# Expert down products in three fp32r passes, their weights split beforehand by ScalarE and GpSimd, and the turnings of the hidden units moved

### What does this kernel compute?

```python
def L1_ffn(x, gate_w, w1, w2, shared_w1, shared_w2):       # x: (4, 256, 256)
    xf = x.reshape(-1, 256)
    shared_out = silu_and_mul(xf @ shared_w1.T) @ shared_w2.T      # hidden 352
    probs = softmax(xf @ gate_w.T)                                 # 16 experts
    routing_weights, selected = top_k(probs, 6)
    combine = zeros((T, 16)).at[arange(T)[:, None], selected].add(routing_weights)
    act = silu_and_mul(einsum('th,eoh->teo', xf, w1))              # hidden 176 each
    moe_out = einsum('te,tei,ehi->th', combine, act, w2)
    return moe_out + shared_out

x = x + L0_attn(layernorm(x)); x = x + L0_ffn(layernorm(x))
x = x + L1_attn(layernorm(x)); return x + L1_ffn(layernorm(x))
```

### What was edited?

Each chunk's down product becomes three fp32r passes: high activations with high weights, low activations with high weights, high activations with low weights. ScalarE copies the down weights, two chunks at a time (`down_halves`, 13 parts), into a rounded high copy `down_high`; GpSimd subtracts it from the weights and leaves the rest in `fuse_low` (`down_low`). `down_high` lies where attention's buffers lay, so its parts wait for the attention steps that read them. ScalarE's copy of a turned group is now rounded to fp32r, and VectorE subtracts it from PSUM for the low part (`turned_low`). Groups 0 to 4 are turned one unit sooner and copied one unit sooner; group 5 is turned right behind unit 17, and group 6 between the sums of groups 4 and 5.

```diff
+DOWN_PARTS = [(c, min(c + 2, -(-18 * 176 // 128))) for c in range(0, -(-18 * 176 // 128), 2)]
...
+    down_high = sb("down_high", [128, 4 * SEQ + 2 * 1024 + 8 * (D + 1) + 3 * 4 * KEYS], R32)
+    HMTP = sb("HMTP", [128, 5, 512], R32)
...
-    HMT = [QT[:, :, :].rearrange("p f n -> p (f n)")[:, i * 512:(i + 1) * 512] for i in range(2)]
+    HMT = [[HMTP[:, 2 * n + i, :] for i in range(2)] for n in range(2)]
...
     def moe_down(c):
-        return moe_down_place[:, c * D:(c + 1) * D]
+        o = MOE_N + c * D
+        return down_high[:, c * D:(c + 1) * D], fuse_low[:, o:o + D]
+
+    def down_part(i):
+        a, b = DOWN_PARTS[i]
+        o = MOE_N + a * D
+        return moe_down_place[:, a * D:b * D], down_high[:, a * D:b * D], fuse_low[:, o:o + (b - a) * D]
...
         def moe_turn(g):
             e.wait_ge(*at("moeh", group_unit(g)))
             if g >= 2:
-                e.wait_ge(*at("hmt", g - 2))
+                e.wait_ge(*at("hmtlo", g - 2))
...
         def moe_sum(g, part=slice(0, 4)):
             e.wait_ge(*at("hmt", g))
+            e.wait_ge(*at("hmtlo", g))
             e.wait_ge(*at("x4"))
             for i, c in list(enumerate(GROUP_CHUNKS[g]))[part]:
-                e.wait_ge(*at(f"w_moed{min(c // 8, 2)}"))
+                e.wait_ge(*at("dh", c // 2))
+                e.wait_ge(*at("dl", c // 2))
                 n = LAST_CHUNK if c == MOE_CHUNKS - 1 else 128
-                p = x.matmul(bank[2][:, 0:256], HMT[g % 2][0:n, i * 128:i * 128 + 128], moe_down(c)[0:n, :], start=c == 0,
-                             stop=c == MOE_CHUNKS - 1, skip_group_check=True)
+                for k, (a, b) in enumerate(((0, 0), (1, 0), (0, 1))):
+                    p = x.matmul(bank[2][:, 0:256], HMT[a][g % 2][0:n, i * 128:i * 128 + 128], moe_down(c)[b][0:n, :],
+                                 start=c == 0 and k == 0, stop=c == MOE_CHUNKS - 1 and k == 2, skip_group_check=True)
...
         turned_to = summed_to = 0
         for u in range(UNITS):
             moe_up(u)
-            while group_unit(turned_to) <= u - 2:
+            if u == UNITS - 1:
                 moe_turn(turned_to)
                 turned_to += 1
             while summed_to < turned_to and group_unit(summed_to) <= u - 4:
                 moe_sum(summed_to)
                 summed_to += 1
-
-        while summed_to < GROUPS:
-            moe_sum(summed_to, slice(0, 2))
-            if turned_to < GROUPS:
+            while group_unit(turned_to) <= u - 1 and turned_to < GROUPS - 2:
                 moe_turn(turned_to)
                 turned_to += 1
-            moe_sum(summed_to, slice(2, 4))
-            summed_to += 1
+
+        moe_sum(GROUPS - 3)
+        moe_turn(GROUPS - 1)
+        moe_sum(GROUPS - 2)
+        moe_sum(GROUPS - 1)
...
+        def down_halves(i):
+
+            a, b = DOWN_PARTS[i]
+            e.wait_ge(*at(f"w_moed{min((b - 1) // 8, 2)}"))
+            e.wait_ge(*at("score", 3))
+            if b > 4:
+                e.wait_ge(*at("latq", 1))
+            if b > 12:
+                e.wait_ge(*at("l1o", 7))
+            if b > 20:
+                e.wait_ge(*at("l1t", 7))
+            of, high, _ = down_part(i)
+            x.copy(high, of).then_inc(*mark("dh", i))
...
         turn_copy(1, 1, small("nw")[:, 2:3])
+        down_halves(0)
         ffn_silu(1, 0)
+        down_halves(1)
         ffn_silu(1, 1)
...
             l1_shares(j)
+        for i in range(2, 5):
+            down_halves(i)
         e.wait_ge(*at("nb", 4, 0))
...
         x.copy(HT[:, :, 0:TILE], v).then_inc(*mark("ht4"))
+        down_halves(5)
...
         for u in range(UNITS):
-            while group_unit(copied) <= u - 3:
+            while group_unit(copied) <= u - 2 and copied < GROUPS - 2:
                 moe_turned(copied)
                 copied += 1
             moe_silu(u)
+            if u >= 1 and u + 5 < len(DOWN_PARTS):
+                down_halves(u + 5)
...
+        def turned_low(g):
+            e.wait_ge(*at("hmt", g))
+            if g >= 2:
+                e.wait_ge(*at("moes", g - 2))
+            b = bank[turned_bank[g % 2]]
+            whole = [c for c in GROUP_CHUNKS[g] if c < MOE_CHUNKS - 1]
+            if len(whole) < len(GROUP_CHUNKS[g]):
+                o = len(whole) * 128
+                x.tensor_tensor(HMT[1][g % 2][0:LAST_CHUNK, o:o + 128], b[0:LAST_CHUNK, o:o + 128],
+                                HMT[0][g % 2][0:LAST_CHUNK, o:o + 128].bitcast(F32), ALU.subtract)
+            n = len(whole) * 128
+            x.tensor_tensor(HMT[1][g % 2][:, 0:n], b[:, 0:n], HMT[0][g % 2][:, 0:n].bitcast(F32), ALU.subtract).then_inc(*mark("hmtlo", g))
+
         for u in range(UNITS):
+            while group_unit(copied) <= u - 2 and copied < GROUPS - 2:
+                turned_low(copied)
+                copied += 1
...
+        def down_low(i):
+
+            e.wait_ge(*at("dh", i))
+            of, high, low = down_part(i)
+            x.tensor_tensor(low, of, high.bitcast(F32), ALU.subtract).then_inc(*mark("dl", i))
...
         split(5)
+        down_low(0)
+        down_low(1)
         rsqrt(2, 1)
...
         for u in range(6, HIGH_SLOTS):
             split(u)
+        down_low(2)
+        down_low(3)
         rsqrt(4, 0)
+        down_low(4)
+        down_low(5)
         e.wait_ge(*at("cw"))
-        for u in range(HIGH_SLOTS, UNITS):
-            split(u)
+        split(14)
+        split(15)
+        down_low(6)
+        down_low(7)
+        split(16)
+        split(17)
+        for i in range(8, len(DOWN_PARTS)):
+            down_low(i)
```

More of the change, by code:

```diff
@@ L144, in program @@
     moe0_low = sb("moe0_low", [128, MOE_N], R32)
+    dead = ExitStack()
+    QT = sb("QT", [128, 4, SEQ], of=dead)
+    MT = sb("MT", [128, 2, 1024], of=dead)
+    NTW = sb("NTW", [128, 8, D + 1], of=dead)
+    P = [sb(f"P{i}", [128, 4, KEYS], of=dead) for i in range(3)]
+    KT = sb("KT", [128, 4, NT, 3, WINDOW], of=dead)
+    PTd = [sb(f"PTd{i}", [128, 512], of=dead)[:, :] for i in range(2)]
+    dead.close()
+    down_high = sb("down_high", [128, 4 * SEQ + 2 * 1024 + 8 * (D + 1) + 3 * 4 * KEYS], R32)
+    HMTP = sb("HMTP", [128, 5, 512], R32)
     moe_down_place = fuse_place[:, MOE_N:MOE_N + MOE_CHUNKS * D]
@@ L199, in program @@
     VKX = [rope_place[:, t * HEADS * VKW:(t + 1) * HEADS * VKW].rearrange("p (h c) -> p h c", c=VKW) for t in range(NT)]
-    QT = sb("QT", [128, 4, SEQ])
-    KT = sb("KT", [128, 4, NT, 3, WINDOW])
-    P = [sb(f"P{i}", [128, 4, KEYS]) for i in range(3)]
     mx = sb("mx", [128, 8, 4])
-    PTd = [sb(f"PTd{i}", [128, 512])[:, :] for i in range(2)]
     rd = sb("rd", [128, 8, 4])
-    MT = sb("MT", [128, 2, 1024])
     RT = sb("RT", [128, 2, L1H])
-    NTW = sb("NTW", [128, 8, D + 1])
     baccw = sb("bacc", [128, D + 1])
@@ L1064, in moe_turned @@
                 o = len(whole) * 128
-                x.copy(HMT[g % 2][0:LAST_CHUNK, o:o + 128], b[0:LAST_CHUNK, o:o + 128])
-            x.copy(HMT[g % 2][:, 0:len(whole) * 128], b[:, 0:len(whole) * 128]).then_inc(*mark("hmt", g))
+                x.copy(HMT[0][g % 2][0:LAST_CHUNK, o:o + 128], b[0:LAST_CHUNK, o:o + 128])
+            x.copy(HMT[0][g % 2][:, 0:len(whole) * 128], b[:, 0:len(whole) * 128]).then_inc(*mark("hmt", g))
         for u in range(UNITS):
-            while group_unit(copied) <= u - 3:
+            while group_unit(copied) <= u - 2 and copied < GROUPS - 2:
                 moe_turned(copied)
@@ L1441, in vector @@
         x.tensor_scalar(cw[:, :], cw[:, :], rs[:, 4, 0:1], None, ALU.mult).then_inc(*mark("cw"))
+        copied = 0
+        def turned_low(g):
[10 more added lines that the diff above has]
+            x.tensor_tensor(HMT[1][g % 2][:, 0:n], b[:, 0:n], HMT[0][g % 2][:, 0:n].bitcast(F32), ALU.subtract).then_inc(*mark("hmtlo", g))
         for u in range(UNITS):
+            while group_unit(copied) <= u - 2 and copied < GROUPS - 2:
+                turned_low(copied)
+                copied += 1
             e.wait_ge(*at("moea", u))
@@ L1452, in vector @@
                                        op1=ALU.mult).then_inc(*mark("moeh", u))
+        while copied < GROUPS:
+            turned_low(copied)
+            copied += 1
         e.wait_ge(*at("moes", GROUPS - 1))
```

### What did one profiled run look like?

How to read it: one execution, slowest core, us unless ns; L and a number is a source line. 1 busy time by engine, 2 the same in 40 slices (tenths; PEclk the granted TensorE clock), 3 DMA queues, 4 the chain that set the end, 5 groups by cost and what they waited for, 6 DMA issues and landing times.

```text
span 168.6 us, 3107 instructions; the slowest of 8 cores (148.6 to 168.6 us)
## 1 busy us (share of the span) xinstructions
PE 162.7 (96%) x1171; PEld 137.2 (81%) x1171; DVE 75.5 (45%) x234; ACT 71.5 (42%) x223; POOL 79.9 (47%) x108
## 2 busy tenths in 40 slices
PE   7999899999999999999999999999998999999993
PEld 7755586778988989999888995787666999999971
DVE  1679955358331554233276356756414621121101
ACT  3035478978510322302033647774712743234220
POOL 1548965999250493946011129999401499000000
PEclk9998888888888888888888888888888888888887
DMA  4999999999999100000079961800000000000000
GB/s 74 258 293 325 325 314 353 339 321 333 330 306 303 58 0 0 4 0 0 0 228 269 313 220 33 249 6 0 0 4 0 0 0 0 0 4 0 0 0 31
DMA packets 5166, 22.31 MB, mean 132 GB/s; under 512 B 672, under 2 KB 1568, under 8 KB 3488
## 3 DMA queue, kind: packets, MB, share of 16 engines
q1 hardware_dynamic: 5152, 22.13, 42.3%
HBM read 21.99 MB, written 0.13 MB: 131 GB/s over the span
## 4 chain that ended last, share of the span: by engine, by line
PE 87%; DMA 8%; SPq 2%; DVE 1%; issue 0%; ACT 0%
PE ps L770 12%; PE ps L790 8%; DMA fuse_place<-in_w 8%; PE ps L540 8%; PE ps L477 5%; PE ps L485 5%; PE ps L549 4%; PE ps L661 3%; PE ps L702 3%; PE ps L449 3%; PE ps L436 3%; PE ps L427 3%; PE ps L343 3%; PE ps L708 3%; PE ps L679 3%; PE ps L642 3%
## 5 line engine op out<-in xcount | busy, mean ns | idle before, releaser
L1472 POOL TENSOR_TENSOR rs<-ve,negh 128x1 f32<-128x1 f32 x11 | 6.0, 552 | 40.2 <-DVE ve L1087 16.3
L1468 POOL TENSOR_TENSOR mlp_low<-mlp_place,high 128x704 fp32r<-128x704 f32 x12 | 20.2, 1687 | 1.0
L1451 DVE SCALAR_TENSOR_TENSOR rope_place<-SG,cw,ps 128x176 f32<-128x176 f32 x16 | 6.4, 398 | 21.3 <-ACT SG L1049 21.3
L1049 ACT ACTIVATE SG<-ps,rs 128x176 f32<-128x176 f32 x18 | 7.1, 407 | 17.7 <-PE ps L770 17.7
L790 PE MATMUL ps<-fuse_place,QT 128*128 128x256 f32 (+1 forms) x50 | 14.6, 438 | 0.0
L1466 POOL TENSOR_SCALAR high<-mlp_place 128x704 fp32r<-128x704 f32 x12 | 9.4, 780 | 9.4 <-PE ps L619 5.7
L540 PEld LDWEIGHTS ps<-HT,mlp_place 128*128 128x128 f32 x96 | 13.2, 223 | 0.2
L540 PE MATMUL ps<-HT,mlp_place 128*128 128x128 f32 x96 | 13.1, 308 | 0.0
L790 PEld LDWEIGHTS ps<-fuse_place,QT 128*128 128x128 f32 (+1 forms) x50 | 10.6, 221 | 1.8 <-ACT QT L1066 0.5
L1520 POOL TENSOR_TENSOR bacc<-bacc,btmp 128x256 f32<-128x256 f32 x15 | 11.3, 753 | 1.3
L770 PE MATMUL ps<-high,HThi 128*128 128x352 f32 x36 | 11.1, 393 | 0.6 <-ACT HThi L1042 0.6
(11 more groups left out here) (220 smaller groups left out, 385.8 us busy)
## 6 DMA issues: line engine op xcount, KB each, us to landing
fuse_place<-in_w SPq DMA_DIRECT2D x4, 1158.0 KB, 14.2
mlp_place<-in_w SPq DMA_DIRECT2D x4, 1056.0 KB, 11.9
mlp_place<-in_w SPq DMA_DIRECT2D x3, 768.0 KB, 24.7
mlp_place<-in_w SPq DMA_DIRECT2D x4, 512.0 KB, 21.5
fuse_place<-in_w SPq DMA_DIRECT2D x2, 1024.0 KB, 12.1
fuse_place<-in_w SPq DMA_DIRECT2D x1, 1152.0 KB, 6.4
moe_place<-in_w SPq DMA_DIRECT2D x1, 1056.0 KB, 19.1
fuse_place<-in_w SPq DMA_DIRECT2D x1, 1056.0 KB, 7.1
```

The lines of the kernel that those rows point to most:

```text
L1468: x.tensor_tensor(low, unit_w(u), high.bitcast(F32), ALU.subtract).then_inc(*mark("split", u))
```

### How fast was the old version?

| | |
|---|---|
| device time, median of 3 | 171.41 us (170.67 to 171.54) |
| the profiled execution's own time | 170.39 us |
| its span, slowest core (core 0) | 168.6 us |
| spans of cores 0, 1, 6, 7; granted clock | 168.2 to 168.6 us; 0.828 |
| spans of cores 2, 3, 4, 5; granted clock | 148.6 to 149.3 us; 0.997 to 1.000 |
| PE / PEld busy | 162.7 us (96%) / 137.2 us (81%) |
| DVE / ACT / POOL busy | 75.5 (45%) / 71.5 (42%) / 79.9 us (47%) |
| chain that ended last | PE 87%, DMA 8%, SPq 2%, DVE 1% |

### What was predicted before the run?

TensorE was taken to set the time in the experts' stage: 3.3 us less work over 25 chunks, against 0.3 to 0.7 us of costs, made 2.8 us less, so 168.6 us, range 167.5 to 170.2.

### What happened to the run time?

The edit saved 1.6% of the run time.

| | before | after |
|---|---|---|
| device time, median of 10 runs each | 170.64 us (170.19 to 171.54) | 167.98 us (167.72 to 169.1) |
| ratio after to before | | 0.9842, interval 0.9792 to 0.9892 |
| profiled span, slowest core | 168.6 us | 166.1 us |
| from the experts' first matmul to VectorE's last add | 37.03 us | 34.46 us |

The kernel became 1.6% faster, 2.66 us (by the interval, 1.1 to 2.1%). TensorE's granted clock differs between pairs of cores, from one execution to the next, and between chips; a core at a mean of 0.83 takes some 16 to 20 us longer than one at 1.0. The slowest core sets the time, and it ran at 0.83 in both kernels.

A forecast was written before the change was run, and what follows sets the result against it.

The forecast's parts named there:

- 0.394 a chunk: Experts' down sums on TensorE: three passes cost 0.394 us a chunk against 0.526 us in plain fp32.
- 0.137 us: Down sums: weight loads, one for each pass, may hold a pass to 0.137 us, leaving 2.9 us of gain.
- The other side of the forecast: Down sums: loads of 75 passes do not overlap, 0.22 us each, kernel 174.8 us; chance of slower by over 0.5% 0.05.
- 0.3 to 0.7 us: Experts' stage: total cost of TensorE's new waits and of GpSimd slowing VectorE, set against 3.3 us less work.
- its 3.3 us: Down sums on TensorE: 0.131 us less work for each of 25 chunks, 3.3 us in all.
- 0.1 and 0.2 us behind unit 17: After unit 17: TensorE waits 0.1 us for unit 16's product and 0.2 us for group 6's low part.
- some tenths: Before the experts' stage: GpSimd's subtraction may slow VectorE's 0.48 us step beside it by some tenths of a us.
- 4.5 us against 5.8: Behind unit 17: five turnings and nine chunks, 0.7 + 3.5 us, plus waits of 0.1 and 0.2 us, against 5.8 before.
- its 0.3 us of waiting: Behind unit 17: the added waits of 0.1 us for unit 16's product and 0.2 us for group 6's low part.
- the allowance: Experts' stage: the 0.3 to 0.7 us of costs for waits and a slowed VectorE step, set against 3.3 us less work.

### Why was the prediction right, and where a step of it missed?

The forecast was 168.6 us, 2.8 us under a kernel before of 171.41; measured were 167.98 us against 170.64, 2.66 us less. Terms used below: a chunk is 128 hidden values, whose product with 256 columns of down weights is summed; up to four chunks are a group, which TensorE turns (transposes) before ScalarE copies it out of PSUM; its low part is what VectorE then subtracts. The stage runs from the experts' first matmul to VectorE's last add: 37.03 us before, 34.46 us after.

**The main cause of the gain is TensorE's work in the down products.** A chunk cost 0.526 us in plain fp32 and costs 0.40 us in three fp32r passes, at the granted clock of 0.81 (of the upper level, 2.4 GHz) of the experts' stage. Three units with a group of four chunks repeat every 5.38 us instead of 5.88, and still every 5.88 us in a kernel with the new order and plain fp32. Over 25 chunks this is 3.15 us less; 0.59 us was given back at the first sum. The forecast had 0.394 a chunk, from the 0.18 us of a 352-column pass in proportion, and named 0.137 us as the most that weight loads might ask for; a pass took 0.133. That step held. The Trainium skill, FP8 and Floating Point Precision, TensorE Precision Notes, says that true FP32 takes four passes through the array; the trace agrees, as 0.526 is 4 times 0.13.

**The weight loads do not add up.** The other side of the forecast was a kernel of 174.8 us, each load costing its 0.22 us. With one of the three passes left out of the changed kernel its stage fell by 2.68 us at a clock of 1.0, 0.119 us a pass in the rows; 0.22 us would have made it 5.5.

**The passes need the new order.** The forecast added up passes and moved turnings as if they were independent. They are not. On cores at a mean clock of 0.83, the new order with plain fp32 saved 0.11 us of the stage (36.92 us against 37.03); the passes with the old order took spans of 166.9 to 167.6 us against 168.0 to 168.7, about 1.0 us less; both together save 2.57 us of the stage. So about 1.5 us (2.57 - 0.11 - 1.0) come only from having both. At a clock of 1.0, where the passes with the old order were profiled, the reason is in the rows: there TensorE stands idle 2.15 us for the low parts of turned groups, as VectorE's subtraction (0.56 us for three chunks) now follows ScalarE's copy (0.48 us) before a sum may start. Turned sooner, with a whole sum in between, the low parts are ready in time, all but that of group 6, whose sum starts 0.1 us late at 0.81. That this is also what happens at 0.83 is argued, not shown: no profile of the passes alone fell there.

**The waits: the total held by luck, and one place was missed.** The forecast took 0.3 to 0.7 us off its 3.3 us: 0.1 and 0.2 us behind unit 17, for unit 16's product and group 6's low part, and some tenths in case GpSimd stretched VectorE's 0.48 us step before the stage. Against the kernel before, neither was a loss. VectorE's step took 0.48 us again, and GpSimd's subtractions ended at 128.00, ahead of its own step for the norm, the power, at 128.76. Behind unit 17 the work up to the last add took 4.71 us instead of 5.87: 1.16 us less, where nine chunks of 0.126 us are 1.13. Some waiting did come (with the order alone this part took 5.65 us, which less 1.13 would be 4.52), but the new order itself saves as much there. The forecast's own figures, 4.5 us against 5.8, save more than its passes are worth (9 * 0.131 = 1.2 us), so its 0.3 us of waiting was not to be taken off once more.

The loss came at a place to which the forecast gave no cost: ScalarE's weight copies inside the stage. One stands between the SiLUs of units 1 and 2 and puts unit 2's product at 5.44 us into the stage. With the order alone it is at 4.93, just when TensorE comes to the first turning, which used to stand a unit later. The turning started 0.5 us late, and the first sum 0.59 us later than before. That this is about the size of the allowance, and the total therefore right, is luck. At a clock of 1.0, where this could be tried, the copies begun two units later brought the turning 0.40 us forward and made the stage 0.43 us shorter.

### What carries over to other kernels?

A matmul split into three fp32r passes is worth what its columns cost less, and that depends on the clock: here 0.126 us a chunk at 0.81, 0.072 us at 1.0. It also puts one more engine's step between a result and its use, so the order has to be moved with it; each half alone can be slower than none (at 1.0 the order alone took 0.5% more, the passes alone 0.6% more, both together 0.45% less). When a step is moved a unit sooner, look up when its input is ready on the first round, where the engines are still starting up, and what else their queues got in front of it.

### What did the runs show of the hardware?

- **The same program takes 151 or 170 us.** The kernel before had a median of 170.64 us in one comparison and 151.16 us on another chip, and on a third it took 151.03 to 152.12 us in some executions and 170.14 to 171.71 in others. Core by core, in its profiled execution, cores 0, 1, 6 and 7 at a mean granted clock of 0.828 took 168.2 to 168.6 us, the other four at 1.0 took 148.6 to 149.3 us. The Trainium skill, TensorE: Matmul & The Clock Gate, "Seeing it yourself", tells of a peak-current limit that takes a whole die to 13/16 of the clock, 0.8125. The 0.81 of the stage agrees, and in the changed kernel's profiled execution all eight cores were at a mean of 0.83; but that it takes a whole die does not hold: here the limited cores come in pairs, 0 and 1 at 0.828 beside 2 and 3 at 1.0.
- **An fp32r pass does not follow the clock.** With 256 columns it takes 0.133 us at 0.81 and 0.119 us at 1.0, 1.12 times, while a plain fp32 chunk takes 0.526 and 0.430 us, 1.22 times. So a chunk saves 0.126 us at 0.81 and 0.072 us at 1.0; over 25 chunks that is 1.35 of the 1.82 us by which the gains of the stage differ (2.57 and 0.75 us). Most of the rest is the first sum, which comes 0.98 us later than before at 1.0 and 0.59 at 0.81. Rows of the kernel before on core 2, at 1.0:

```profile
58.40 5.52 PE L540 MATMUL ps<-HT,mlp_place 128*128 128x128 f32 x48
...
122.18 0.49 PE L770 MATMUL ps<-high,HTlo 128*128 128x352 f32 x2
122.51 1.89 PE L790 MATMUL ps<-fuse_place,QT 128*128 128x256 f32 x8
124.05 0.67 PE L770 MATMUL ps<-high,HThi 128*128 128x352 f32 x2
124.56 0.48 PE L770 MATMUL ps<-mlp_low,HThi 128*128 128x352 f32 x2
124.88 0.48 PE L770 MATMUL ps<-high,HTlo 128*128 128x352 f32 x2
```

  Four fp32 chunks are 1.54 us to the next start and the 0.18 us by which that pair is longer (0.51 instead of 0.33), 1.72 us. Two fp32r passes of 352 columns are 0.32 or 0.33 us here and 0.36 us at 0.81, again 1.12 times. At either clock the two kinds of pass are to each other nearly as their columns (0.162 to 0.119 us and 0.181 to 0.133, both 1.36; the columns 1.375), although both load 128 columns of weights. A load fits into every 0.119 us, as the shorter pass shows, so it does not set the longer one, which is slowed as much. Nothing here asks for the load as the cause; what holds fp32r passes back at 1.0 stays open. The Trainium skill, TensorE: Matmul & The Clock Gate, "LDWEIGHTS (loading the stationary operand)", gives columns divided by 1.2 GHz for a load, for 128 columns an estimate of 0.107 us, which is less than either pass. A load's own row in the trace is longer, 0.19 us at 1.0, and overlaps the next; no run took the load away. 48 plain fp32 instructions of 128 columns, each with a load, come every 5.52 / 48 = 0.115 us, hardly sooner than passes of twice the columns; there the load may set the pace.
